# Summing weighted scan states in pairs with an adding DMA before TensorE transposes them

## The chip, the core and the metric

One NeuronCore of a Trainium2 chip. The metric is the device time of one execution in microseconds (us), the lowest being best; the kernel before was run three times.

## What is computed

x has 2 batches of 512 tokens with 256 channels. Each token is normalised to `xn`; the result is `x` plus a selective state-space layer of `xn` plus a mixture of experts of `xn`. The part that the change touches is the state-space layer:

```python
def step(h, inp):
    dA, bx, c = inp
    h = dA * h + bx
    y = jnp.einsum('bdn,bn->bd', h, c)
    return (h, y)
_, ys = jax.lax.scan(step, h0, (dA_t, BX_t, C_t))
y = jnp.moveaxis(ys, 0, 1) + D * x
...
C = jnp.einsum('tk,tke->te', routing_weights, jax.nn.one_hot(selected, E, dtype=x.dtype))
expert_out = jax.vmap(lambda wg, wu, wd: _swiglu(x, wg, wu, wd))(Wg, Wu, Wd)
moe_out = jnp.einsum('te,eth->th', C, expert_out)
out = (moe_out + jax.nn.sigmoid(x @ Wsg) * shared)
```

with 256 channels d, 16 states n, 8 experts of width 176 and a shared one of width 704. y is a sum over the 16 states n of h times c.

## The kernel before, in words

Tokens lie along the free axis and channels on the 128 partitions, in KC = 2 halves, for the scan; for the output, tokens lie on the partitions. Every engine's order is written out by hand, with semaphores between engines.

The scan goes in S = 32 steps, s = 16 b + n: one state n of one batch b, all 512 tokens at once. For each step SP loads one row of B and one of C, spread to all partitions (`bb`, `cc`, three buffers each); POOL multiplies it into `bx` (`drive`, L342, two buffers); ACT writes the decay exp(delta A) into PSUM (`decay`, L495); DVE runs the recurrence in place in PSUM (`scan`, L660) and multiplies by c into SBUF (`weigh_h`, L669), into slot s % 2 of `hc`. PE then transposes `hc` into the accumulator of the batch, adding it to what is there (`turn_y`, L857: 8 transposes of 128x128 a step). So the sum over n is made in PSUM, by PE. `weigh_h(s)` waits for `y_done`, that is for the transposes of step s - 2.

The feed-forward part goes in NF = 34 chunks k, each of 128 hidden columns of one batch, in a loop that runs beside the scan. PE computes `up(k)` and `gated(k)` (6 matmuls each, L803), `down(k - 1)` (L847) and then `turn_y(k - 1)`. ACT takes tanh of the gate (`tanh`, L505, tile `th`), DVE weighs the up half (`weigh_up`, L683, tile `qs`) and forms the gate (`silu`, L689, tile `ag`), POOL multiplies both (`hidden`, L356, tile `hid`), which `down(k)` reads. There is one PSUM bank for each of up and gate, so `up(k + 1)` waits for `qs(k)` and `gated(k + 1)` for `ag(k)`.

In its loop step k, DVE does, in this order: scan and weigh_h of s = k - 1 for both halves, `weigh_up(k)`, `silu(k)`. POOL does `drive(k)`, then in some steps `low_w` (the low part of the next weights, L323), `add_delta` (L361, k = 10, 11) or `make_u` (L367, k = 13, 15), then `hidden(k)`, and after it in odd steps from 17 to 31 `skip_mul` or `skip_add` (L374, L380). `low_w` stands in steps 1 to 4 and in the even steps from 12 to 28; a last one of half width stands in step 29. Below, ag(k) or hid(k) is the instruction of loop step k, scan(s) or hc(s) that of scan step s. PE's loop step k holds `up(k)`, `gated(k)`, `down(k - 1)` and the transposes.

At the end `finish(b)` (L708) adds the accumulator of batch b to the output rows, for b = 0 in step 33 and for b = 1 last.

Of the kernel before, what the change touches and what calls it, by code (L numbers as in the profile page):

```python
# [5 lines left out]
ALU = mybir.AluOpType  # L6
# [6 lines left out]
P = 128  # L13
NB = 2
L = 512
H = 256
KC = H // P
TB = L // P
NT = NB * TB
R = 64  # L20
N = 16
# [23 lines left out]
NF = len(FFN)  # L45
S = NB * N
WARM = 16


def whole(k):  # L50
# [16 lines left out]
DA, G, U, ACC = 0, 2, 3, 4  # L67


def build(nc, x, w, wproj, wdt, alog, dskip, consts, out):  # L70
    ctx = ExitStack()
    with ctx:
        def sb(name, shape, dt=F32):
            return ctx.enter_context(nc.sbuf_tensor(name, shape, dt))

        def sem(name):
            return ctx.enter_context(nc.semaphore(name))

        def sems(name, n):
            return [sem(f"{name}{k}") for k in range(n)]  # L80
# [20 lines left out]
        ident = con[:, 0:P]  # L101
# [19 lines left out]
        bb = sb("bb", [P, 3, L])  # L121
        cc = sb("cc", [P, 3, L])
        bx = sb("bx", [P, 2, KC, L])
        hc = sb("hc", [P, 2, KC, L])
        th = sb("th", [P, 2, L])
        ag = sb("ag", [P, 2, L])
        qs = sb("qs", [P, 2, L])
# [59 lines left out]
        scanned = sem("scanned")  # L187
        hc_ready = sem("hc_ready")
        y_done = sem("y_done")
        skip_ready = sem("skip_ready")  # L190
        y_final = sem("y_final")

# [18 lines left out]
        def acc(b):  # L211
            return ps[:, ACC + 2 * b:ACC + 2 * b + 2, :].rearrange("p a (j d) -> p (a j) d", d=H)
# [105 lines left out]
        @block.gpsimd  # L318
        def _(pool):
            def low_w(m):  # L320
                pool.wait_ge(wh_ready, m + 1)
                s, n = m % WS, columns(m)
                pool.tensor_tensor(wg_l[:, s, 0:n], w_r[:, s, 0:n], wg_h[:, s, 0:n].bitcast(F32), ALU.subtract)\  # L323
                    .then_inc(wl_ready, 1)

            def replicate(b):
                t = tiles(b)
                pool.wait_ge(gate_ready, b + 1)
                r = rep[:, b, :, :]
                pool.tensor_copy(r[:, :, 0:SHARED], rsum[:, t, 1:2].to_broadcast([P, TB, SHARED]))  # L330
                pool.tensor_copy(r[:, :, SHARED:P].rearrange("p t (e f) -> p t e f", e=E),
                                 gate[:, t, :, None].to_broadcast([P, TB, E, EACH])).then_inc(rep_ready, 1)

            def drive(s):
                b = s // N
                pool.wait_ge(b_in[s % 3], 16 * (s // 3 + 1))
                if s % N == 0:
                    pool.wait_ge(u_ready, KC * (b + 1))
                if s >= 2:
                    pool.wait_ge(scanned, KC * (s - 1))  # L340
                bs = bb[:, s % 3, :]
                pool.tensor_tensor(bx[:, s % 2, :, :], u[:, :, tokens(b)], bs[:, None, :].to_broadcast([P, KC, L]),  # L342
                                   ALU.mult).then_inc(bx_ready, KC)

            def drive_first():
                pool.wait_ge(b_in[0], 16)
                for kc in range(KC):
                    pool.wait_ge(u_ready, kc + 1)
                    pool.tensor_tensor(bx[:, 0, kc, :], u[half(0, kc)], bb[:, 0, :], ALU.mult).then_inc(bx_ready, 1)

            def hidden(k):
                pool.wait_ge(ag_ready, k + 1)
                pool.wait_ge(q_ready, k + 1)
                if k >= 2:
                    pool.wait_ge(down_done, k - 1)
                pool.tensor_tensor(units(hid, k), units(ag, k), units(qs, k), ALU.mult).then_inc(hid_ready, 1)  # L356

            def add_delta(kc):
                pool.wait_ge(soft_ready, KC + 1)
                pool.wait_ge(z_out, KC)  # L360
                pool.tensor_tensor(delta[half(1, kc)], delta[half(1, kc)], soft[:, kc, :], ALU.add)\  # L361
                    .then_inc(delta_ready, 1)

            def make_u(kc):
                pool.wait_ge(delta_ready, KC + kc + 1)
                pool.wait_ge(xnT_act, NB)
                pool.tensor_tensor(u[half(1, kc)], delta[half(1, kc)], xnT[half(1, kc)], ALU.mult).then_inc(u_ready, 1)  # L367

            def skip_mul(i):
                t = slice(2 * i, 2 * i + 2)  # L370
                if i == 0:
                    pool.wait_ge(dsk_in, 16)
                    pool.wait_ge(xnT_ps, NB)
                pool.tensor_tensor(xn[:, t, :], xn[:, t, :], dsk[:, None, :].to_broadcast([P, 2, H]), ALU.mult)\  # L374
                    .then_inc(pool_chain, 1)

            def skip_add(i):
                t = slice(2 * i, 2 * i + 2)
                pool.wait_ge(pool_chain, i + 1)
                pool.tensor_tensor(xt[:, t, :], xt[:, t, :], xn[:, t, :], ALU.add).then_inc(skip_ready, 1)  # L380

            pool.memset(warm[:, :], 0.0).then_inc(warm_ready, 1)  # L382
            pool.memset(eg[:, :, SM:SM + 1], 1.0)
            pool.memset(eg[:, :, SM + 1:], 0.0).then_inc(eg_set, 1)
            low_w(0)
            low_w(1)
            pool.wait_ge(nm_ready, NB)
            low_w(2)
            replicate(0)
            drive_first()  # L390
            hidden(0)
            for k in range(1, NF - 1):
                if k == 7:
                    replicate(1)
                if k < S:
                    drive(k)
                for m in range(3, CHUNKS):
                    if (m == k + 2 if m < WS else k == first_k(m) - 2):
                        low_w(m)
                if k in (10, 11):  # L400
                    add_delta(k - 10)
                if k in (13, 15):
                    make_u((k - 13) // 2)
                hidden(k)
                if 17 <= k <= 31 and k % 2:
                    i = (k - 17) // 4
                    if k % 4 == 1:
                        skip_mul(i)
                    else:
                        skip_add(i)  # L410
# [160 lines left out]
        def _(dve):  # L571
# [91 lines left out]
            def weigh_h(s, kc):  # L663
                dve.wait_ge(scanned, KC * s + kc + 1)
                if kc == 0:
                    dve.wait_ge(c_in[s % 3], 16 * (s // 3 + 1))
                    if s >= 2:
                        dve.wait_ge(y_done, s - 1)
                dve.tensor_tensor(hc[:, s % 2, kc, :], ps[:, DA + kc, :], cc[:, s % 3, :], ALU.mult)\  # L669
                   .then_inc(hc_ready, 1)  # L670

            def weigh_up(k):
# [24 lines left out]

            def finish(b):
                dve.wait_ge(skip_ready, 2 * NB)
                dve.wait_ge(y_done, N * (b + 1))  # L700
                last = max(k for k in range(NF) if FFN[k][1] == b)
                for k in range(2):
                    if last == NF - 1 and k == 0:
                        dve.wait_ge(down_half, 1)
                    else:
                        dve.wait_ge(down_done, last + 1)
                    t = slice(TB * b + 2 * k, TB * b + 2 * k + 2)
                    dve.tensor_tensor(xt[:, t, :], xt[:, t, :], acc(b)[:, 2 * k:2 * k + 2, :], ALU.add)\  # L708
                       .then_inc(y_final, 1)
# [40 lines left out]
        def _(pe):  # L750
# [80 lines left out]
            def down(k):  # L831
# [17 lines left out]
                                     start=first and j % 2 == 0, stop=True, skip_group_check=True)  # L849
                last.then_inc(down_done, 1)  # L850

            def turn_y(s):
                b = s // N
                for kc in range(KC):
                    pe.wait_ge(hc_ready, KC * s + kc + 1)
                    for j in range(TB):
                        last = pe.matmul(acc(b)[:, j, kc * P:(kc + 1) * P], hc[:, s % 2, kc, j * P:(j + 1) * P], ident,  # L857
                                         is_transpose=True, start=False, stop=True, skip_group_check=True)
                last.then_inc(y_done, 1)

            def wake(count):
# [20 lines left out]
            for k in range(2, 5):  # L882
                up(k)
                gated(k)
                down(k - 2)
                turn_y(k - 2)
            turn_x(1)
            down(3)
            turn_y(3)
            for k in range(5, NF):  # L890
                up(k)
                if whole(k):
                    gated(k)
                if k == 6:
                    turn_small(1)
                if k == 7:
                    turn_gates(1)
                    full_rank(1, 0)
                down(k - 1)
                if k - 1 < S:  # L900
                    turn_y(k - 1)
                if k == 5:
                    project_x(1)
                if k == 7:
                    full_rank(1, 1)
# [56 lines left out]
```

## Time and profile before

| what | value |
|---|---|
| median of 3 runs | 207.35 us (207.25 to 207.35) |
| the profiled execution | 207.37 us, its span 205.2 us |
| PE busy | 197.4 us, 96% of the span |
| DVE busy | 181.9 us, 89% |
| POOL busy | 155.4 us, 76% |
| ACT busy | 93.6 us, 46% |
| TensorE clock granted | full speed in all slices |
| main DMA queue | 25.86 MB, 39.2% of the 16 engines' time |

The span goes from the first to the last instruction of the profile; the execution's own time has 2.2 us more around it. Busy time is the sum of the stretches in which an engine has an instruction under way. Instructions of one engine overlap a little, so the distance from one start to the next is what an instruction costs its engine when nothing is waited for.

### The profile page before, as it was taken

To read this page: it belongs to the slowest core of one execution; us is meant where nothing else is said; L and a number is where in the kernel's file an instruction comes from. 1 tells how busy PE (TensorE), PEld (TensorE's weight loads), DVE (VectorE), ACT (ScalarE), POOL (GpSimd) and SP (SyncE) were. 2 spreads that over 40 slices of the span, in tenths; PEclk is the share of its full clock that TensorE was granted. 3 is DMA by queue.
4 is the path that set the end of the run, shared out by engine and by line. 5 is a ranking of instruction groups with operands and counts; after the bars stand their busy time and mean duration, and the time that the engine had idled before them with its cause. 6 is when DMAs were issued, how large, how long until landed. Compare 5 with 4: busy or idle time off the path is not lost.

```text
span 205.2 us, 3016 instructions
## 1 busy us (share of the span) xinstructions
PE 197.4 (96%) x994; PEld 160.4 (78%) x994; DVE 181.9 (89%) x265; ACT 93.6 (46%) x151; POOL 155.4 (76%) x106
## 2 busy tenths in 40 slices
PE   7699999999999999999999999999999999999983
PEld 2348788987877888888888888888888888888772
DVE  2889999999998799999999999999999999999962
ACT  2599855654266943434343433434343434433110
POOL 1145999986465689998888697979797979997420
PEclk9999999999999999999999999999999999999999
DMA  6915942333321547655533525163333233200033
GB/s 178 356 46 198 381 141 102 102 104 105 102 45 57 193 134 241 218 165 169 168 141 115 171 80 201 48 232 99 104 86 97 73 94 103 96 25 0 0 105 103
DMA packets 14761, 26.57 MB, mean 129 GB/s; under 512 B 1689, under 2 KB 4186, under 8 KB 14746
## 3 DMA queue, kind: packets, MB, share of 16 engines
q1 hardware_dynamic: 14202, 25.86, 39.2%
q10 hardware_dynamic: 544, 0.52, 0.7%
q8 instruction: 8, 0.13, 0.2%
q14 instruction: 7, 0.06, 0.1%
HBM read 24.93 MB, written 1.18 MB: 127 GB/s over the span
## 4 chain that ended last, share of the span: by engine, by line
PE 92%; DVE 4%; DMA 2%; issue 1%; ACT 0%; DVEq 0%
PE ps L803 45%; PE ps L847 28%; PE ps L857 14%; PE ps L784 2%; PE ps L774 2%; DMA xt<-x 2%; PE ps L763 1%; DVE stats L582 1%; DVE qs L683 1%; PE ps L797 0%; DVE proj L620 0%; PE ps L790 0%; DVE xnT L610 0%; DVE hid L696 0%; DVE xt L708 0%
## 5 line engine op out<-in xcount | busy, mean ns | idle before, releaser
L660 DVE TENSOR_TENSOR_SCAN ps<-ps,bx 128x512 f32<-128x512 f32 x64 | 78.2, 1223 | 0.0
L342 POOL TENSOR_TENSOR bx<-u,bb 128x1024 f32<-128x1024 f32 x31 | 74.3, 2398 | 0.0
L495 ACT ACTIVATE ps<-delta,A 128x512 f32<-128x512 f32 x64 | 44.3, 691 | 59.5 <-DVE hc L669 59.5
L847 PE MATMUL ps<-w_r,hid 128*128 128x256 f32 (+1 forms) x272 | 64.4, 379 | 0.6 <-DVE hid L696 0.6
L356 POOL TENSOR_TENSOR hid<-ag,qs 128x512 f32<-128x512 f32 (+1 forms) x33 | 42.2, 1280 | 25.8 <-DVE ag L689 25.5
L847 PEld LDWEIGHTS ps<-w_r,hid 128*128 128x128 f32 (+1 forms) x272 | 51.2, 189 | 9.8 <-issue 1.8
L803 PE MATMUL ps<-xh,wg_h 128*128 128x512 f32 x132 | 56.1, 425 | 0.3 <-DVE qs L683 0.2
L803 PE MATMUL ps<-xl,wg_h 128*128 128x512 f32 x132 | 52.0, 394 | 0.0
L803 PE MATMUL ps<-xh,wg_l 128*128 128x512 f32 x132 | 52.0, 394 | 0.0
L669 DVE TENSOR_TENSOR hc<-ps,cc 128x512 f32<-128x512 f32 x64 | 44.3, 692 | 2.2
L505 ACT ACTIVATE th<-ps 128x512 f32<-128x512 f32 (+1 forms) x34 | 20.2, 594 | 34.0 <-PE ps L803 33.8
L857 PE MATMUL ps<-con,hc 128*128 128x128 f32 x256 | 33.2, 273 | 0.0
L857 PEld LDWEIGHTS ps<-con,hc 128*128 128x128 f32 x256 | 29.9, 141 | 3.5 <-issue 0.3
L689 DVE SCALAR_TENSOR_TENSOR ag<-th,ps 128x512 f32<-128x512 f32 (+1 forms) x34 | 23.3, 685 | 9.4 <-ACT th L505 9.4
L803 PEld LDWEIGHTS ps<-xh,wg_h 128*128 128x128 f32 x132 | 24.8, 188 | 6.0 <-issue 1.6
L803 PEld LDWEIGHTS ps<-xh,wg_l 128*128 128x128 f32 x132 | 24.8, 188 | 6.1
L323 POOL TENSOR_TENSOR wg_l<-w_r,wg_h 128x512 fp32r<-128x512 f32 (+1 forms) x17 | 21.2, 1249 | 10.8 <-ACT wg_h L441 9.5
L803 PEld LDWEIGHTS ps<-xl,wg_h 128*128 128x128 f32 x132 | 24.9, 189 | 5.0 <-issue 0.7
L683 DVE TENSOR_TENSOR qs<-ps,cb 128x512 f32<-128x512 f32 x32 | 21.8, 680 | 0.2 <-ACT cb L482 0.2
L441 ACT ACTIVATE wg_h<-w_r 128x512 fp32r<-128x512 f32 (+1 forms) x17 | 10.3, 606 | 0.0
L863 PE MATMUL ps<-warm 128*128 128x512 bf16 x22 | 6.7, 456 | 1.3 <-POOL warm L382 1.3
L582 DVE BATCH_NORM_STATS2 stats<-xt 128x6 f32<-128x256 f32 x8 | 3.0, 418 | 4.0 <-DMA xt<-x 4.0
(74 smaller groups left out, 88.3 us busy)
## 6 DMA issues: line engine op xcount, KB each, us to landing
bb<-rows SPq DMA_DIRECT2D x32, 256.0 KB, 3.8
cc<-rows SPq DMA_DIRECT2D x32, 256.0 KB, 3.5
w_r<-w SPq DMA_DIRECT2D x17, 384.0 KB, 3.4
out<-xt SPq DMA_DIRECT2D x3, 256.0 KB, 2.4
xt<-x SPq DMA_DIRECT2D x1, 512.0 KB, 5.2
xt<-x SPq DMA_DIRECT2D x1, 256.0 KB, 3.2
xt<-x ACTq DMA_DIRECT2D x1, 256.0 KB, 3.7
out<-xt ACTq DMA_DIRECT2D x1, 256.0 KB, 2.2
```

Of the source, the lines that this page charges most:

```text
L323: pool.tensor_tensor(wg_l[:, s, 0:n], w_r[:, s, 0:n], wg_h[:, s, 0:n].bitcast(F32), ALU.subtract)\
L342: pool.tensor_tensor(bx[:, s % 2, :, :], u[:, :, tokens(b)], bs[:, None, :].to_broadcast([P, KC, L]), ALU.mult).then_inc(bx_ready, KC)
L356: pool.tensor_tensor(units(hid, k), units(ag, k), units(qs, k), ALU.mult).then_inc(hid_ready, 1)
L495: act.activation(ps[:, DA + kc, :], delta[:, kc, tokens(b)], ACT.Exp, scale=A[:, kc * N + n:kc * N + n + 1]).then_inc(dA_ready, 1)
L505: act.activation(units(th, k), gate_rows(k), ACT.Tanh, scale=0.5).then_inc(th_ready, 1)
L660: dve.tensor_tensor_scan(ps[:, DA + kc, :], ps[:, DA + kc, :], bx[:, s % 2, kc, :], 0.0, ALU.mult, ALU.add).then_inc(scanned, 1)
L669: dve.tensor_tensor(hc[:, s % 2, kc, :], ps[:, DA + kc, :], cc[:, s % 3, :], ALU.mult)\
L683: dve.tensor_tensor(units(qs, k), up_rows(k), weight, ALU.mult).then_inc(q_ready, 1)
L689: dve.scalar_tensor_tensor(units(ag, k), units(th, k), 1.0, gate_rows(k), ALU.add, ALU.mult)\
L803: last = pe.matmul(ps[:, bank, :], gate_up(wt, m, part * KC + kc), xs[:, kc, tokens(b)], start=kc == 0 and k == 0, stop=kc == KC - 1 and k ...
L847: last = pe.matmul(acc(b)[:, j, :], units(hid, k)[:, j * P:(j + 1) * P], w_r[0:rows_used, m % WS, 2 * KC * P:], start=first and j % 2 == 0 ...
L857: last = pe.matmul(acc(b)[:, j, kc * P:(kc + 1) * P], hc[:, s % 2, kc, j * P:(j + 1) * P], ident, is_transpose=True, start=False, stop=Tru ...
```

## The change

The `hc` tile gets four slots instead of two (HS = 4). Steps go in pairs: for p = 0 to 14 (PAIRS = 15) POOL issues, once steps 2p and 2p + 1 are weighed, a DMA from slot 2p % 4 to slot (2p + 1) % 4 that adds to what stands there. It is issued in POOL's loop step 2p + 2, ahead of `hidden`. PE waits for it (`summed`) and transposes the sum alone (`turn_pair`), in its loop step 2p + 4 (pair 0 just ahead of step 5). Steps 30 and 31 are transposed by themselves, as before. `weigh_h(s)` now waits for `pair_done`, that is for the transpose of the pair that last used its slot.

```diff
+PAIRS = S // 2 - 1
+HS = 4
...
-        hc = sb("hc", [P, 2, KC, L])
+        hc = sb("hc", [P, HS, KC, L])
...
+        summed = sems("summed", 2)
+        pair_done = sem("pair_done")
...
+            def add_pair(p):
+                pool.wait_ge(hc_ready, KC * 2 * (p + 1))
+                pool.dma_start(hc[:, (2 * p + 1) % HS, :, :], hc[:, 2 * p % HS, :, :], accum_op=ALU.add)\
+                    .then_inc(summed[p % 2], 16)
+
...
+                if k % 2 == 0 and k // 2 <= PAIRS:
+                    add_pair(k // 2 - 1)
                 hidden(k)
...
-                    if s >= 2:
-                        dve.wait_ge(y_done, s - 1)
-                dve.tensor_tensor(hc[:, s % 2, kc, :], ps[:, DA + kc, :], cc[:, s % 3, :], ALU.mult)\
+                    if s >= HS:
+                        dve.wait_ge(pair_done, s // 2 - 1)
+                dve.tensor_tensor(hc[:, s % HS, kc, :], ps[:, DA + kc, :], cc[:, s % 3, :], ALU.mult)\
                    .then_inc(hc_ready, 1)
...
-                dve.wait_ge(y_done, N * (b + 1))
+                dve.wait_ge(pair_done, N // 2 if b == 0 else PAIRS)
+                if b:
+                    dve.wait_ge(y_done, 2)
...
+            def turn(s, kc):
+                b = s // N
+                for j in range(TB):
+                    last = pe.matmul(acc(b)[:, j, kc * P:(kc + 1) * P], hc[:, s % HS, kc, j * P:(j + 1) * P], ident,
+                                     is_transpose=True, start=False, stop=True, skip_group_check=True)
+                return last
+
+            def turn_pair(p):
+                pe.wait_ge(summed[p % 2], 16 * (p // 2 + 1))
+                for kc in range(KC):
+                    last = turn(2 * p + 1, kc)
+                last.then_inc(pair_done, 1)
+
             def turn_y(s):
-                b = s // N
                 for kc in range(KC):
                     pe.wait_ge(hc_ready, KC * s + kc + 1)
-                    for j in range(TB):
-                        last = pe.matmul(acc(b)[:, j, kc * P:(kc + 1) * P], hc[:, s % 2, kc, j * P:(j + 1) * P], ident,
-                                         is_transpose=True, start=False, stop=True, skip_group_check=True)
+                    last = turn(s, kc)
                 last.then_inc(y_done, 1)
...
                 down(k - 2)
-                turn_y(k - 2)
             turn_x(1)
             down(3)
-            turn_y(3)
+            turn_pair(0)
...
                 down(k - 1)
-                if k - 1 < S:
+                if k % 2 == 0 and k // 2 - 2 < PAIRS:
+                    turn_pair(k // 2 - 2)
+                if 2 * PAIRS <= k - 1 < S:
                     turn_y(k - 1)
```

POOL's order before, from hidden(17) to hidden(19); L323 is `low_w`, L342 `drive`, L356 `hidden`, L374 and L380 the two skip steps:

```order
L356 TENSOR_TENSOR hid<-ag,qs 128x512 [waits down_done,q_ready,ag_ready]
L374 TENSOR_TENSOR xn<-xn,dsk 128x512 [waits xnT_ps,dsk_in]
L342 TENSOR_TENSOR bx<-u,bb 128x1024 [waits scanned,b_in0]
L323 TENSOR_TENSOR wg_l<-w_r,wg_h 128x512 [waits wh_ready]
L356 TENSOR_TENSOR hid<-ag,qs 128x512 [waits down_done,q_ready,ag_ready]
L342 TENSOR_TENSOR bx<-u,bb 128x1024 [waits scanned,b_in1]
L356 TENSOR_TENSOR hid<-ag,qs 128x512 [waits down_done,q_ready,ag_ready]
```

The same place now; L329 is `low_w`, L348 `drive`, L362 `hidden`, L366 the adding DMA, L385 and L391 the skip steps:

```order
L362 TENSOR_TENSOR hid<-ag,qs 128x512 [waits down_done,q_ready,ag_ready]
L385 TENSOR_TENSOR xn<-xn,dsk 128x512 [waits xnT_ps,dsk_in]
L348 TENSOR_TENSOR bx<-u,bb 128x1024 [waits scanned,b_in0]
L329 TENSOR_TENSOR wg_l<-w_r,wg_h 128x512 [waits wh_ready]
L366 DMA hc<-hc 128x1024 [waits hc_ready]
L362 TENSOR_TENSOR hid<-ag,qs 128x512 [waits down_done,q_ready,ag_ready]
L348 TENSOR_TENSOR bx<-u,bb 128x1024 [waits scanned,b_in1]
L362 TENSOR_TENSOR hid<-ag,qs 128x512 [waits down_done,q_ready,ag_ready]
```

One row is new: the DMA issue between `low_w` and `hidden` of the even step. Nothing else moved.

PE's order before, around the end of step 9; L803 is `gated` and then `up`, L847 `down`, L857 the transposes of one step:

```order
L847 MATMUL ps<-w_r,hid 128x256 [waits hid_ready,w_in1]
L847 MATMUL ps<-w_r,hid 128x256 x3
L857 MATMUL ps<-con,hc 128x128 [waits hc_ready]
L857 MATMUL ps<-con,hc 128x128 x3
L857 MATMUL ps<-con,hc 128x128 [waits hc_ready]
L857 MATMUL ps<-con,hc 128x128 x3
L803 MATMUL ps<-xh,wg_h 128x512 [waits q_ready,wl_ready,xl_ready]
```

PE's order now, the end of step 9, and behind the "..." that of step 10; L818 is `gated` and then `up`, L862 `down`, L870 the transposes:

```order
L862 MATMUL ps<-w_r,hid 128x256 [waits hid_ready,w_in1]
L862 MATMUL ps<-w_r,hid 128x256 x3
L818 MATMUL ps<-xh,wg_h 128x512 [waits q_ready,wl_ready,xl_ready]
...
L862 MATMUL ps<-w_r,hid 128x256 [waits hid_ready,w_in2]
L862 MATMUL ps<-w_r,hid 128x256 x3
L870 MATMUL ps<-con,hc 128x128 [waits summed1]
L870 MATMUL ps<-con,hc 128x128 x7
L818 MATMUL ps<-xh,wg_h 128x512 [waits q_ready,wl_ready,xl_ready]
```

In odd steps `down` is now followed at once by `up` of the next step. In even steps the eight transposes follow `down` as before, but wait for the adding DMA instead of DVE.

## Rows read from the trace of the kernel before

**Rows 1.** The page: busy time by engine, and the lines of the chain that ended last

```profile
PE 197.4 (96%) x994; PEld 160.4 (78%) x994; DVE 181.9 (89%) x265; ACT 93.6 (46%) x151; POOL 155.4 (76%) x106
...
PE ps L803 45%; PE ps L847 28%; PE ps L857 14%; PE ps L784 2%; PE ps L774 2%; DMA xt<-x 2%; PE ps L763 1%; DVE stats L582 1%; DVE qs L683 1%; PE ps L797 0%; DVE proj L620 0%; PE ps L790 0%; DVE xnT L610 0%; DVE hid L696 0%; DVE xt L708 0%
```

**Rows 2.** Chain in order of time: start us, us, what

```profile
102.68 1.73 PE ps L847 x8
104.40 0.87 PE ps L857 x8
105.28 2.79 PE ps L803 x12
...
131.37 0.87 PE ps L857 x8
...
190.24 3.04 PE ps L803 x12
```

**Rows 3.** DVE's timeline: start us, us, engine, line, operation, [idle before it, releaser]

```profile
36.79 1.22 DVE L660 TENSOR_TENSOR_SCAN ps<-ps,bx 128x512 f32<-128x512 f32 x1
...
65.59 0.69 DVE L689 SCALAR_TENSOR_TENSOR ag<-th,ps 128x512 f32<-128x512 f32 x1 [0.84 <-ACT th L505]
...
72.04 0.69 DVE L689 SCALAR_TENSOR_TENSOR ag<-th,ps 128x512 f32<-128x512 f32 x1 [1.44 <-ACT th L505]
...
76.98 0.68 DVE L689 SCALAR_TENSOR_TENSOR ag<-th,ps 128x512 f32<-128x512 f32 x1
...
81.90 0.68 DVE L689 SCALAR_TENSOR_TENSOR ag<-th,ps 128x512 f32<-128x512 f32 x1
...
103.34 0.69 DVE L689 SCALAR_TENSOR_TENSOR ag<-th,ps 128x512 f32<-128x512 f32 x1 [0.38 <-ACT th L505]
...
105.21 0.69 DVE L669 TENSOR_TENSOR hc<-ps,cc 128x512 f32<-128x512 f32 x1
...
190.02 1.22 DVE L660 TENSOR_TENSOR_SCAN ps<-ps,bx 128x512 f32<-128x512 f32 x1
```

**Rows 4.** POOL's timeline, the same columns

```profile
33.28 2.40 POOL L342 TENSOR_TENSOR bx<-u,bb 128x1024 f32<-128x1024 f32 x1
...
66.36 1.28 POOL L356 TENSOR_TENSOR hid<-ag,qs 128x512 f32<-128x512 f32 x1 [2.23 <-DVE ag L689]
...
72.81 1.28 POOL L356 TENSOR_TENSOR hid<-ag,qs 128x512 f32<-128x512 f32 x1 [2.82 <-DVE ag L689]
...
76.41 1.28 POOL L361 TENSOR_TENSOR delta<-delta,soft 128x512 f32<-128x512 f32 x1
77.73 1.29 POOL L356 TENSOR_TENSOR hid<-ag,qs 128x512 f32<-128x512 f32 x1
...
116.12 1.30 POOL L374 TENSOR_TENSOR xn<-xn,dsk 128x512 f32<-128x512 f32 x1
117.38 2.39 POOL L342 TENSOR_TENSOR bx<-u,bb 128x1024 f32<-128x1024 f32 x1
119.72 1.28 POOL L323 TENSOR_TENSOR wg_l<-w_r,wg_h 128x512 fp32r<-128x512 f32 x1
120.95 1.28 POOL L356 TENSOR_TENSOR hid<-ag,qs 128x512 f32<-128x512 f32 x1
122.19 2.40 POOL L342 TENSOR_TENSOR bx<-u,bb 128x1024 f32<-128x1024 f32 x1
125.69 1.27 POOL L356 TENSOR_TENSOR hid<-ag,qs 128x512 f32<-128x512 f32 x1 [1.09 <-DVE ag L689]
```

**Rows 5.** ACT's timeline around step 8

```profile
64.96 0.60 ACT L505 ACTIVATE th<-ps 128x512 f32<-128x512 f32 x1 [1.12 <-PE ps L803]
...
71.43 0.58 ACT L505 ACTIVATE th<-ps 128x512 f32<-128x512 f32 x1
```

**Rows 6.** SP's timeline, one issue; the page's DMA queue and one load's landing

```profile
102.76 0.43 SPq L260 DMA_DIRECT2D bb<-rows  x1
...
q1 hardware_dynamic: 14202, 25.86, 39.2%
...
xt<-x SPq DMA_DIRECT2D x1, 512.0 KB, 5.2
```

## The prediction

> **What bounds the kernel now.** I read the page first. PE is busy 96% of the span and DVE 89% [rows 1]; the chain that ended last runs over PE for 92%, in matmuls of three kinds: the up and gate products (L803), the down products (L847) and the transposes of the weighted states (L857, 14%) [rows 1]. So I went to the chain in order of time: in the steady part a step is 2.79 (L803) + 1.73 (L847) + 0.87 (L857) = 5.39 us, one after the other with nothing between them, and up and gate of step 32 begin at 190.24, behind ag(31) [rows 2]. DVE's timeline says how close the next bound is: with no wait ag(10) to ag(11) takes 81.90 - 76.98 = 4.92 us [rows 3]. Up to step 7 it waits for almost nothing; ag(8) is the first to wait for th, 0.84, and a typical step after it waits 0.38 [rows 3]. POOL's timeline is the third view: in the second half it sits still for only 1.09 us in two steps, and in even steps its hid starts with no wait at all, after ag is done [rows 4].
>
> **PE.** A step's transpose goes from 32 to 17 times (15 pairs and steps 30, 31). 15 x 0.87 = 13.1 us leave PE. Two steps then take 2 x 5.39 - 0.87 = 9.91 us, 4.96 a step. The place counts: up to step 7 DVE is the bound, so the turns removed before step 6 give nothing (PE anyway waits for xl and qs there). The turn of step 6 (in PE's step 7) is the first that lies on the path: gated(8), th(8) and ag(8) come 0.84 earlier (DVE's own wait there, [rows 3]). ACT then holds th(9) back: two activations and two table loads stand between th(8) at 64.96 and th(9) at 71.43 [rows 5], so the whole piece moves by the same 0.87 and no further: ag(9) 72.04 - 0.87 = 71.17, hid(9) 72.81 - 0.87 = 71.94 [rows 4]. At the end one transpose is added: in PE's step 32 turn_pair(14) stands beside turn_y(31), behind ag(31), where PE is the path: +0.87.
>
> **DVE** keeps all its instructions. From ag(9) at 71.17 its 22 steps to ag(31) need 22 x 4.92 = 108.2, so scan(31), which begins at 190.02 now [rows 3], cannot begin before 71.17 + 108.2 + 0.6 + 0.1 (the small wait before qs(31)) = 180.1. PE alone would allow 190.24 - 12 x 0.87 = 179.8 (12 turns fewer from step 7 to 31). The new wait for pair_done is for a turn that PE runs in step s itself, one step later than y_done demanded. From the end of gated(s) the turn needs 1.73 + 0.87 = 2.60 us, weigh_h(s) comes 105.21 - 102.68 = 2.53 after it where PE is the bound [rows 2, 3], and later wherever DVE or POOL is; I cost the wait at nothing.
>
> **POOL** gets 15 DMA issues, in steps 2, 4 .. 30, each ahead of hid. Let X be POOL's time for one. What stands behind it is hid (for PE's down), then drive (for the next scan). Up to step 8 there is room: drive(3) ends at 35.68 and its scan starts at 36.79, 1.1 us later (the same holds for 4 and, per issue, 5), and hid(8) waits 2.23 [rows 3, 4]. From hid(9) on there is none. POOL's own work from hid(9) to the end of drive(30), from start to start [rows 4]: 21 hid x 1.24 = 26.0; 21 drive x 2.34 = 49.1 (+0.1 to the end of the last); 2 add_delta x 1.32 = 2.6; 9 low_w x 1.23 + one of half width, by estimate 0.7 = 11.8; 2 make_u of the same width x 1.28 = 2.6; 7 skip steps x 1.26 = 8.8. Sum 101.0, plus ten issues (steps 10 to 28). drive(30) ends at 71.94 + 101.0 + 10X = 172.9 + 10X. scan(30) starts there, and scan(31) one DVE step later (4.92 + 0.1; the issue of step 30 hides in it): **scan(31) at 178.0 + 10X**, and not before 180.1. Over two steps this is 9.70 + X for POOL against 9.91 for PE and 9.84 for DVE: with any X over 0.2 POOL is the new bound.
>
> **X.** The trace has no DMA issued by POOL. The nearest from below is SP's issue of a 256 KB transfer over 128 partitions, 0.43 us [rows 6]; from above, POOL's own pass over 128x512, 1.28, or in the worst case one over 128x1024, 2.40 [rows 4]. POOL is the engine that must do it, so its own rows are nearer than SP's; the list for 128 partitions of 4 KB is still less than 512 elements in each. I take 1.0. Ends: 0.43 gives scan(31) at 182.3, that is -7.7 + 0.87 = -6.9; 2.40 gives 202.0 and, with the room of steps 2 and 4 exceeded twice by 1.3, 204.6: +15.5. With X = 1.0: 188.0 - 190.02 + 0.87 = **-1.15 us**. Break-even is X = 1.12. The profiled execution took 207.37 us (span 205.2, 2.2 around it), which is the median of the runs, 207.35, within 0.02. 207.37 - 1.15 = **206.2**.
>
> The Trainium skill, page "DMA: Bandwidth & Descriptors", section "Latency and other measured facts", puts the first byte of a DMA issued by GpSimd at about 1 us, which it lays to the cores writing the descriptors, and that of one issued by SP or ACT at 0.6. Taking these for X is an estimate by that page: 1.0 gives the same 206.2, 0.6 would give 202.2. No run here shows either.
>
> **The transfer itself.** Issued ahead of hid(18) (120.95), it is wanted by PE's turn of step 20, at 131.37 in the chain less the 0.87 of the turn that goes: 9.5 us [rows 2, 4]. A 512 KB load lands in 5.2 [rows 6]. An adding one reads both sides; from below 5.2, from above twice that, 10.4. I take the lower half, as the queue takes only 39% of the engines' time [rows 6], and cost it at nothing; past 9.5 PE waits, and past about 11.5 the loop from hc over the sum and the turn to hc two pairs later lengthens. Queue: 25.86 MB took 39.2% of 205.2 = 80 us; 15 x 0.5 MB more is 24 us, 49 if both reads count: 51 to 63% in all. bb, cc and w_r are asked for three or more steps ahead, so they hide.
>
> **Rivals.** (A) The forecast: X from 0.85 to 1.15, POOL bounds, 204.7 to 207.7. Chance 0.40. (B) The issue is cheap, X under 0.85: PE's saving comes through until DVE stops it. For it: POOL's small operations and SP's issue are short. At 0.43, 200.5; at the floor of 180.1, 207.37 - 9.9 + 0.87 = 198.3. Chance 0.23. (C) The issue costs more than PE gives back, X over 1.15: POOL's hid and drive come late, scan waits for bx, and the time is over 207.7; at 1.24 it is 208.6, at 1.5 212. For it: POOL is a software engine, and every pass over 512 columns costs 1.27 or more. It decides at X = 1.12. One way to it: the descriptors are held up until a running DVE instruction lets go, up to one scan of 1.22, on average half of it: X = 1.6, 213. Against: POOL's passes over 128x512 take 1.27 to 1.30 whatever DVE does beside them [rows 4]. The Trainium skill, page "SBUF — State Buffer", section "SBUF: two separate sides", states this lock for DVE instructions in a two-port mode; every DVE instruction of these steps reads PSUM. Chance of C 0.29, 0.06 of it for the hold. (D) The sum lands too late for the turn: PE waits at L870, over 11.5 us a pair grows by half of what is over. At 14: 12 pairs x 1.25 = +15. Chance 0.08. That the change doesn't do what it says is no rival: the transposes go in any case.
>
> **The numbers.** What a measurement can tell from no change is about 0.2%, 0.4 us; faster by more than that needs X under 1.07. That is B and two thirds of A: 0.23 + 0.26 = 0.49. Within 0.2%: X from 1.07 to 1.16, 0.09. Slower: C, D and the rest of A: 0.29 + 0.08 + 0.05 = 0.42. The likeliest is A, at 206.2; its own range is 204.7 to 207.7. The range for 8 in 10 goes from X = 0.43 (200.5) to X = 1.5 (212.5 with the early steps' loss); outside are the cheap end of B (0.06), the dear end of C and most of D (0.14).
>
> **What would show it.** PE: 17 x 8 transposes, chain share of L857's successor near 7%. POOL busy without a gap from hid(9) to drive(31) but for the issues; gaps of X behind low_w in even steps; scan(k) waiting for bx on DVE in place of ag for th. If th waits remain and POOL idles, X was small (B). If PE waits at the transpose for the DMA, it is D. If DVE waits at weigh_h for PE, my zero for pair_done was wrong. Wrong at the root would be a POOL that goes on with its next pass while descriptors are being written: X would be near 0 whatever the transfer costs.

## The result and the profile after

The changed kernel takes 204.88 us (204.87 to 205.09) against 207.30 us: a ratio of 0.9887, 95% interval 0.9875 to 0.9898. It is 2.4 us faster. 206.2 was forecast, a gain of 1.15: the direction and the range hold, the size does not, it is half of what came.

The page of the changed kernel, engines and DMA queues, then two groups (line, engine, operation, out<-in, count | busy, mean ns of one | idle before it, releaser); L348 is `drive`, L362 `hidden`, L366 the adding DMA, L673 `scan`, L870 the transposes:

```profile
PE 188.9 (93%) x874; PEld 147.0 (72%) x874; DVE 180.9 (89%) x265; ACT 94.2 (46%) x151; POOL 167.6 (83%) x121
...
q1 hardware_dynamic: 14202, 25.86, 40.5%
q0 software_dynamic: 2160, 7.87, 20.6%
...
L673 DVE TENSOR_TENSOR_SCAN ps<-ps,bx 128x512 f32<-128x512 f32 x64 | 78.3, 1223 | 5.6 <-POOL bx L348 5.6
...
L870 PE MATMUL ps<-con,hc 128*128 128x128 f32 x136 | 17.6, 274 | 0.0
...
hc<-hc POOLq DMA_DIRECT2D x15, 512.0 KB, 6.0
```

PE has 120 transposes fewer and is busy 8.5 us less than in [rows 1]. DVE's wait for th is nearly gone (1.2 us in all) and scan now waits for `bx`, 5.6 us in ten times, where before it never waited for POOL. So the bound has moved from PE to POOL. The sum itself lands in 6.0 us and its queue adds 20.6% of the DMA engines' time.

POOL's timeline, around step 10, 12, 14 and 16, and over the pair 19 and 20 (start us, us, engine, line, operation):

```profile
75.39 1.29 POOL L372 TENSOR_TENSOR delta<-delta,soft 128x512 f32<-128x512 f32 x1
76.62 0.86 POOL L366 DMA_DIRECT2D hc<-hc  x1
77.22 1.59 POOL L362 TENSOR_TENSOR hid<-ag,qs 128x512 f32<-128x512 f32 x1
...
86.86 1.15 POOL L366 DMA_DIRECT2D hc<-hc  x1
87.47 1.87 POOL L362 TENSOR_TENSOR hid<-ag,qs 128x512 f32<-128x512 f32 x1
...
97.72 2.19 POOL L362 TENSOR_TENSOR hid<-ag,qs 128x512 f32<-128x512 f32 x1
...
107.95 2.47 POOL L362 TENSOR_TENSOR hid<-ag,qs 128x512 f32<-128x512 f32 x1
...
122.86 1.64 POOL L362 TENSOR_TENSOR hid<-ag,qs 128x512 f32<-128x512 f32 x1
124.11 1.63 POOL L391 TENSOR_TENSOR xt<-xt,xn 128x512 f32<-128x512 f32 x1
125.36 2.71 POOL L348 TENSOR_TENSOR bx<-u,bb 128x1024 f32<-128x1024 f32 x1
127.69 1.61 POOL L329 TENSOR_TENSOR wg_l<-w_r,wg_h 128x512 fp32r<-128x512 f32 x1
128.92 1.21 POOL L366 DMA_DIRECT2D hc<-hc  x1
129.53 1.93 POOL L362 TENSOR_TENSOR hid<-ag,qs 128x512 f32<-128x512 f32 x1
130.78 3.00 POOL L348 TENSOR_TENSOR bx<-u,bb 128x1024 f32<-128x1024 f32 x1
133.37 1.66 POOL L362 TENSOR_TENSOR hid<-ag,qs 128x512 f32<-128x512 f32 x1
```

This is where X is read. From the issue to the start of hid it is 0.61 us (128.92 to 129.53). But that is not all of it: a hid takes 1.28 before the first issue of a busy stretch, 1.59 after one, 1.87 after two, 2.19 after three, 2.47 after four, while the starts stay 1.25 apart. Read so, part of POOL falls 0.30 behind with each issue, and stays behind until POOL has a pause. Measured that way, X is 0.61 + 0.30 = 0.91. The starts of a pair without it come to 1.25 + 1.25 + 2.33 + 1.23 + 1.25 + 2.33 = 9.64, and 9.64 + 0.91 = 10.55, against 133.37 - 122.86 = 10.51 measured. Behind drive(21), which needs 2.33, hid(21) could start at 133.11 and starts at 133.37: POOL's starts show a hole of 0.26. The part that lags has none, since drive(21) ends at 133.78 and hid(21), 1.25 later, at 135.03.

DVE's timeline at the same pair and at the end:

```profile
123.36 1.23 DVE L673 TENSOR_TENSOR_SCAN ps<-ps,bx 128x512 f32<-128x512 f32 x1 [0.58 <-POOL bx L348]
...
133.88 1.23 DVE L673 TENSOR_TENSOR_SCAN ps<-ps,bx 128x512 f32<-128x512 f32 x1 [0.59 <-POOL bx L348]
...
186.67 1.22 DVE L673 TENSOR_TENSOR_SCAN ps<-ps,bx 128x512 f32<-128x512 f32 x1
```

drive(21) ends at 130.78 + 3.00 = 133.78 and scan(21) starts at 133.88, having waited 0.59. scan(31) starts at 186.67; in [rows 3] it was 190.02. From there to the end of the span it is 16.0 us now and was 15.2: the 0.87 of the transpose added at the end. -3.35 + 0.87 = -2.48 is the whole difference of the two spans (205.2 and 202.7).

### The profile page after: what moved, and what is told of

The parts are those of the page before. It is cut to its first block and busy times, and to the rows that moved or that the text cites. A ratio compares the mean times of both kernels' runs of the same rounds, so it can differ in the third digit from the quotient of the medians.

```text
span 202.7 us, 2792 instructions
## 1 busy us (share of the span) xinstructions
PE 188.9 (93%) x874; PEld 147.0 (72%) x874; DVE 180.9 (89%) x265; ACT 94.2 (46%) x151; POOL 167.6 (83%) x121
## 3 DMA queue, kind: packets, MB, share of 16 engines
q1 hardware_dynamic: 14202, 25.86, 40.5%
q0 software_dynamic: 2160, 7.87, 20.6%
## 5 line engine op out<-in xcount | busy, mean ns | idle before, releaser
L348 POOL TENSOR_TENSOR bx<-u,bb 128x1024 f32<-128x1024 f32 x31 | 86.6, 2795 | 0.0
L673 DVE TENSOR_TENSOR_SCAN ps<-ps,bx 128x512 f32<-128x512 f32 x64 | 78.3, 1223 | 5.6 <-POOL bx L348 5.6
L862 PE MATMUL ps<-w_r,hid 128*128 128x256 f32 (+1 forms) x272 | 65.4, 384 | 5.5 <-POOL hid L362 4.5
L362 POOL TENSOR_TENSOR hid<-ag,qs 128x512 f32<-128x512 f32 (+1 forms) x33 | 55.9, 1695 | 9.5 <-DVE ag L702 9.5
L862 PEld LDWEIGHTS ps<-w_r,hid 128*128 128x128 f32 (+1 forms) x272 | 50.3, 190 | 18.5 <-issue 11.8
L818 PE MATMUL ps<-xh,wg_h 128*128 128x512 f32 x132 | 57.0, 432 | 1.6 <-POOL wg_l L329 0.7
L818 PE MATMUL ps<-xh,wg_l 128*128 128x512 f32 x132 | 52.2, 396 | 0.0
L818 PE MATMUL ps<-xl,wg_h 128*128 128x512 f32 x132 | 52.1, 395 | 0.0
L329 POOL TENSOR_TENSOR wg_l<-w_r,wg_h 128x512 fp32r<-128x512 f32 (+1 forms) x17 | 26.1, 1534 | 10.7 <-ACT wg_h L454 9.4
L818 PEld LDWEIGHTS ps<-xh,wg_h 128*128 128x128 f32 x132 | 24.9, 189 | 8.7 <-issue 4.1
L818 PEld LDWEIGHTS ps<-xh,wg_l 128*128 128x128 f32 x132 | 24.8, 188 | 5.9
L818 PEld LDWEIGHTS ps<-xl,wg_h 128*128 128x128 f32 x132 | 24.9, 189 | 5.3 <-issue 0.7
L366 POOL DMA_DIRECT2D hc<-hc x15 | 18.0, 1201 | 0.6 <-DVE hc L682 0.6
L870 PE MATMUL ps<-con,hc 128*128 128x128 f32 x136 | 17.6, 274 | 0.0
L870 PEld LDWEIGHTS ps<-con,hc 128*128 128x128 f32 x136 | 15.7, 141 | 2.2 <-DMA hc<-hc 0.4
```

Source lines behind the costliest of these rows:

```text
L366: pool.dma_start(hc[:, (2 * p + 1) % HS, :, :], hc[:, 2 * p % HS, :, :], accum_op=ALU.add)\
L673: dve.tensor_tensor_scan(ps[:, DA + kc, :], ps[:, DA + kc, :], bx[:, s % 2, kc, :], 0.0, ALU.mult, ALU.add).then_inc(scanned, 1)
L818: last = pe.matmul(ps[:, bank, :], gate_up(wt, m, part * KC + kc), xs[:, kc, tokens(b)], start=kc == 0 and k == 0, stop=kc == KC - 1 and k ...
L862: last = pe.matmul(acc(b)[:, j, :], units(hid, k)[:, j * P:(j + 1) * P], w_r[0:rows_used, m % WS, 2 * KC * P:], start=first and j % 2 == 0 ...
```

## Experiments

Each was timed beside the kernel before on the same chip (207.2 to 207.35 us). P is the theory that POOL's own time for the issues bounds.

**e1, no DMA.** 

```diff
-                if k % 2 == 0 and k // 2 <= PAIRS:
-                    add_pair(k // 2 - 1)
...
-                pe.wait_ge(summed[p % 2], 16 * (p // 2 + 1))
+                pe.wait_ge(hc_ready, KC * 2 * (p + 1))
```

> The changed kernel without the adding DMA: PE waits for DVE directly and transposes only the odd state of each pair, so the even states 0 to 28 are left out of the output. Theory P (POOL's own time for the 15 issues, X = 0.86 us each, is what bounds from step 9 on): with X = 0 DVE's floor is reached, 198.3 us, and POOL shows waits for ag again. Rival F (PE's later turn and the wait for pair_done, or PE itself, holds the time, not POOL): 204.5 to 205.

200.54 us. F, by which PE's order or its new waits hold the time, falls: without the issues 4.3 us go, with PE's order and the slots unchanged. But the floor of 198.3 is missed by 2.2 as well. DVE's and then POOL's timeline of this run:

```profile
120.55 0.68 DVE L700 SCALAR_TENSOR_TENSOR ag<-th,ps 128x512 f32<-128x512 f32 x1
125.47 0.68 DVE L700 SCALAR_TENSOR_TENSOR ag<-th,ps 128x512 f32<-128x512 f32 x1
126.29 1.23 DVE L671 TENSOR_TENSOR_SCAN ps<-ps,bx 128x512 f32<-128x512 f32 x1 [0.15 <-POOL bx L348]
...
130.63 0.68 DVE L700 SCALAR_TENSOR_TENSOR ag<-th,ps 128x512 f32<-128x512 f32 x1
```

```profile
121.30 1.30 POOL L362 TENSOR_TENSOR hid<-ag,qs 128x512 f32<-128x512 f32 x1 [0.36 <-DVE ag L700]
122.56 1.30 POOL L391 TENSOR_TENSOR xt<-xt,xn 128x512 f32<-128x512 f32 x1
123.82 2.37 POOL L348 TENSOR_TENSOR bx<-u,bb 128x1024 f32<-128x1024 f32 x1
```

One step of DVE takes 4.92 and the next 5.16. ag(19) ends at 121.23; hid, skip and drive follow each other on POOL and drive(20) ends at 126.19; the scan that needs it waits. From the start of ag(19) to the end of drive(20) it is 5.64; DVE is ready for that scan after 4.92 + 0.60 = 5.52. This row of three behind ag is what DVE waits for, although POOL still has pauses. e6 tests it.

**e2, the same transfer from SP.** A plain copy in SP's queue behind `load_c`, POOL issues nothing.

```diff
+            def copy_pair(p):
+                sp.wait_ge(hc_ready, KC * 2 * (p + 1))
+                sp.dma_start(hc[:, (2 * p + 1) % HS, :, :], hc[:, 2 * p % HS, :, :]).then_inc(summed[p % 2], 16)
...
+                if k % 2 == 0 and k // 2 <= PAIRS:
+                    copy_pair(k // 2 - 1)
```

> The same 512 KB from slot to slot at the same place, but as a plain copy issued by SP, so that the odd state is overwritten by the even one (odd states 1 to 29 are left out). The bytes written, the turn's wait and the slots stay; only POOL's issue goes. Theory P: 198.3 to 199.5. Rival T (the transfer, by its traffic beside the loads or by its landing ahead of the turn, holds the time): 204 to 205, since it still runs.

200.46 us, the same as with no transfer at all (e1), and above the expected 199.5 for the reason that e1 showed. T, by which the transfer itself holds the time, falls for a plain copy of this size: 512 KB for each pair, landing in 5.3 us, cost nothing that can be measured. What the adding itself does on the DMA engines was not parted from POOL here; e3 bears on it.

**e3, an eighth of the bytes.**

```diff
-                pool.dma_start(hc[:, (2 * p + 1) % HS, :, :], hc[:, 2 * p % HS, :, :], accum_op=ALU.add)\
+                pool.dma_start(hc[:, (2 * p + 1) % HS, 0, 0:P], hc[:, 2 * p % HS, 0, 0:P], accum_op=ALU.add)\
```

> The adding DMA moves 128 columns of the first half (64 KB) instead of 1024 (512 KB); the rest of the even states is left out. Theory P with a price per issue (P-fixed): still about 0.86 us of POOL for each, 204.9 within 0.5. Theory P with a price by bytes: X of 0.4 or less, 200 to 201. Rival T: 198.3 to 199.5, as the transfer is an eighth.

205.06 us: no faster, though the transfer now lands in 3.8 us instead of 6.0. POOL's timeline of this run:

```profile
129.03 1.25 POOL L366 DMA_DIRECT2D hc<-hc  x1
129.64 1.96 POOL L362 TENSOR_TENSOR hid<-ag,qs 128x512 f32<-128x512 f32 x1
```

The issue is 0.61 ahead of hid as before, and the hid of the busy stretch grow as before (1.59, 1.88, 2.15, 2.45). The price does not go by bytes. With that the traffic of the adding transfer is out as well, both as a load on the DMA engines and as what makes POOL's passes longer.

**e4, a second issue.**

```diff
+                if p:
+                    pool.wait_ge(spare_in, 16 * p)
+                pool.dma_start(spare[:, :], con[:, 0:P]).then_inc(spare_in, 16)
```

> One more small DMA (64 KB, plain, into a spare tile) is issued by POOL behind each adding one. Theory P: ten more issues of 0.86 between steps 10 and 28, and the room of steps 2 and 4 is exceeded: 213.5 to 215. Rival T: 64 KB more beside 512 adds less than 0.5: 204.9 to 205.4. Rival F: 204.9.

211.57 us, 6.7 more than the change. The direction is P's and no other theory's, the size was taken too high. POOL's timeline of this run:

```profile
121.78 1.83 POOL L370 DMA_DIRECT2D hc<-hc  x1
122.36 1.82 POOL L374 DMA_DIRECT2D spare<-con  x1
122.93 2.55 POOL L364 TENSOR_TENSOR hid<-ag,qs 128x512 f32<-128x512 f32 x1
```

The second one costs 0.57, ten of them 5.7 us in the bound stretch. The other 1.0 lies ahead of it: two issues exceed the room of 1.1 in step 2, and scan(3) waits 0.41 for bx. The rest of it can't be read here, because the profiled execution took 212.26, 0.7 more than the median, and loses 1.7 before hid(9). PE's timeline of the same execution:

```profile
39.65 3.49 PE L870 MATMUL ps<-w_r,hid 128*128 128x256 f32 x8 [1.72 <-POOL hid L364]
```

PE stood still for 1.72 us, waiting for hid(3). From 40 to 43 us the granted clock is then 0.50, the lower of the two levels (1.2 GHz), and these eight down matmuls take 3.49 us where the change has 1.97. So in this execution the issues cost time by PE's clock too; in the other three its mean is 0.996 to 1.0.

The second issue is a plain transfer, the first an adding one, and the hid grow by 0.30 for the two together (1.59, 1.88, 2.17, 2.48), as they did for the adding one alone. Whether the 0.30 belongs to the adding was the next question.

**e5, a plain copy from POOL.**

```diff
-                pool.dma_start(hc[:, (2 * p + 1) % HS, :, :], hc[:, 2 * p % HS, :, :], accum_op=ALU.add)\
+                pool.dma_start(hc[:, (2 * p + 1) % HS, :, :], hc[:, 2 * p % HS, :, :])\
```

> The changed kernel with the DMA still issued by POOL, but as a plain copy: the odd state is overwritten by the even one (odd states 1 to 29 are left out). Theory L (the list of an adding transfer is the longer one, and two of POOL's cores fall 0.3 us behind with each): an issue costs 0.6 instead of 0.91, ten of them give back 3 us: 201.5 to 202.5. Rival: adding and plain cost POOL the same: 204.9 within 0.3.

202.19 us, as L has it, by which an adding issue costs POOL more than a plain one. POOL's timeline of this run:

```profile
127.85 0.59 POOL L366 DMA_DIRECT2D hc<-hc  x1
128.46 1.31 POOL L362 TENSOR_TENSOR hid<-ag,qs 128x512 f32<-128x512 f32 x1
```

The issue takes 0.59, hid stands 0.61 behind it, and every hid takes 1.28 to 1.32 again: no part of POOL falls behind. So 0.61 is the price of an issue of 128 rows, and 0.30 that of its being an adding one. (204.88 - 202.19) / 10 issues = 0.27.

**e6, no DMA and the skip steps first.** On top of e1:

```diff
-                hidden(k)
                 if 17 <= k <= 31 and k % 2:
...
+                hidden(k)
```

> The kernel without the DMA (even states 0 to 28 are left out), and the skip steps of the odd steps 17 to 31 ahead of hidden instead of behind it. Theory C (what kept the kernel without DMA at 200.5 instead of 198.3 is that hid, skip and drive stand in a row between ag and the scan that needs drive, 5.15 against DVE's 4.92, seven times): seven times 0.23 come back, 198.7 to 199.1. Rival: something else holds the floor (PE, a load): 200.5.

198.49 us. Theory C, the row behind ag, holds: 2.05 us come back, a little more than the 1.6 of seven steps. DVE takes 4.92 to 4.96 in every step from 9 to 30 and the forecast floor of 198.3 is there.

**e7, the change with the skip steps first.** The same edit on the change itself.

> The change as given, and only the skip steps of steps 17 to 31 ahead of hidden instead of behind it. Output complete. Theory P (two of POOL's cores have no pause: 9.64 + 0.91 = 10.55 a pair, whatever the order): 204.9 within 0.3. Theory C alone (the row hid, skip, drive bounds the change too): 0.2 a pair less in seven pairs, 203.3 to 203.7.

204.87 us, no change at all, as P has it. POOL's timeline of this run:

```profile
123.01 2.64 POOL L362 TENSOR_TENSOR hid<-ag,qs 128x512 f32<-128x512 f32 x1
124.26 3.72 POOL L348 TENSOR_TENSOR bx<-u,bb 128x1024 f32<-128x1024 f32 x1
...
133.28 2.90 POOL L362 TENSOR_TENSOR hid<-ag,qs 128x512 f32<-128x512 f32 x1
```

The starts of a pair are 10.27 apart here, 0.24 less than in the change, but hid takes 2.64 and in the next pair 2.90: its ends are 10.53 apart, so what starts earlier ends no earlier. From there on hid of the odd steps stays near 2.90, and the starts too are 10.5 apart:

```profile
143.82 2.89 POOL L362 TENSOR_TENSOR hid<-ag,qs 128x512 f32<-128x512 f32 x1
...
154.33 2.90 POOL L362 TENSOR_TENSOR hid<-ag,qs 128x512 f32<-128x512 f32 x1
```

This run tells a bound by POOL's total from a bound by the row behind ag. In the change it is the total.

**m1, most pairs.** Pairs 6, 9 and 12 are left to `turn_y`. Each entry below is POOL's step of the issue, the odd state that takes the sum, and PE's step of the turn.

```diff
+GROUPS = [(2, [1], [4]), (4, [3], [6]), (6, [5], [8]), (8, [7], [10]), (10, [9], [12]), (12, [11], [14]), (16, [15], [18]), (18, [17], [20]), (22, [21], [24]), (24, [23], [26]), (28, [27], [30]), (30, [29], [32])]
```

> Pairs 6, 9 and 12 are not summed; their steps are transposed one by one as before. Theory P (POOL 9.64 + 0.91 a pair, PE 9.91; unsummed POOL 9.64, PE 10.78): over three pairs both come to 30.7, 10.24 each instead of 10.52, so 2 to 3 us less than the change as given: 202 to 203. If the engines have no slack to even out between neighbouring pairs: each unsummed pair runs at PE's 10.78 and the kernel is slower than the change, 205 to 206.

206.39 us, 1.5 slower than the change: the even mixture does not come about. PE's and DVE's timelines of this run:

```profile
96.88 1.91 PE L888 MATMUL ps<-con,hc 128*128 128x128 f32 x16
```

```profile
102.25 0.69 DVE L722 SCALAR_TENSOR_TENSOR ag<-th,ps 128x512 f32<-128x512 f32 x1 [1.04 <-ACT th L538]
```

In step 14 the sum of pair 5 and the single step 13 are turned one behind the other, 1.91 us, and ag waits 1.04 for th; the same happens twice more, with 0.94 and 0.95. These three waits, 2.9 us, are more than the loss, so it is put down to the place of the turns. That is not shown: a version with the turns spread was not tried.

**m3, one DMA for two pairs.** Eight slots; the output is complete.

```diff
+HS = 8
...
+                odd = GROUPS[g][1]
...
+                lo = (odd[0] - 1) % HS
+                pairs = hc[:, lo:lo + 2 * len(odd), :, :].rearrange("p (i two) kc l -> p i two (kc l)", two=2)
+                pool.dma_start(pairs[:, :, 1, :], pairs[:, :, 0, :], accum_op=ALU.add).then_inc(summed[g % 4], 16)
```

> One adding DMA for two pairs (1 MB, slots 0 and 2 onto 1 and 3), issued every four steps for steps 0 to 23, with eight slots, and the sums turned three and four steps on; pairs 12 to 14 as in the change. Output complete. Theory P with a price per issue: POOL's time a pair is 9.64 + 0.46 = 10.1, about 0.42 less than now, in six to eight pairs: 201.5 to 202.5. With a price by bytes: 204.9. If the transfer of 1 MB lands too late for its turn: over 205.

204.40 us, 0.5 less than the change, where 2.4 to 3.4 less were expected. POOL's timeline of this run:

```profile
126.81 1.29 POOL L346 TENSOR_TENSOR wg_l<-w_r,wg_h 128x512 fp32r<-128x512 f32 x1
128.03 1.20 POOL L386 DMA_DIRECT2D hc<-hc  x1
128.81 1.74 POOL L379 TENSOR_TENSOR hid<-ag,qs 128x512 f32<-128x512 f32 x1
```

With 256 rows the issue is 0.78 ahead of hid, and hid takes 0.42 to 0.46 more: 1.2, not 0.91. So there is a part by rows after all, about 0.3 for the second 128 rows (the rows of e3 were as many as those of the change, only shorter). POOL's own sum is then (2 x 9.64 + 1.2) / 2 = 10.24 a pair, and 10.5 was measured (on DVE, scans two pairs apart start at 111.97 and 132.96). Once in two pairs hid waits 0.5 for ag, so POOL is not the bound by its total here.

**m4, m3 with the skip steps first.**

> One adding DMA for two pairs as before, and the skip steps ahead of hidden. Output complete. With 256 rows in a transfer the issue was seen at 0.77 + 0.42, so POOL's own sum is (2 x 9.64 + 1.2) / 2 = 10.24 a pair against 10.5 measured for the fours with the skip behind hidden. Theory C (the row hid, skip, drive makes the difference): 0.2 to 0.26 a pair, 202.8 to 203.6. Rival (the fours lose elsewhere): 204.4.

203.53 us, 0.9 less. DVE's timeline of this run:

```profile
132.70 1.23 DVE L693 TENSOR_TENSOR_SCAN ps<-ps,bx 128x512 f32<-128x512 f32 x1 [0.67 <-POOL bx L365]
...
153.19 1.23 DVE L693 TENSOR_TENSOR_SCAN ps<-ps,bx 128x512 f32<-128x512 f32 x1 [0.72 <-POOL bx L365]
```

Two pairs now take 20.49, 10.25 each, which is POOL's own sum. So with POOL's total lower, the row behind ag had become the bound in m3.

**m5, POOL relieved.** The eight skip passes go from POOL to ACT (four activations) and PE (16 transposes). The output is complete.

```diff
-        dsk = sb("dsk", [P, H])
+        dsk = sb("dsk", [P, KC])
+        sk = sb("sk", [P, NB, KC, L])
...
+                act.activation(sk[:, b, kc, :], xnT[half(b, kc)], ACT.Identity, scale=dsk[:, kc:kc + 1])\
+                   .then_inc(skip_ready, 1)
...
+                        pe.matmul(acc(b)[:, j, kc * P:(kc + 1) * P], sk[:, b, kc, j * P:(j + 1) * P], ident,
+                                  is_transpose=True, start=False, stop=True, skip_group_check=True)
```

> The change, and the skip product D*x taken off POOL: ACT scales the transposed x by D, a channel's factor being one per partition there, and PE transposes it into the accumulator like two more states, in steps 9 and 11 (16 transposes, 1.74 us of PE); POOL's eight skip passes go. Output complete. Theory P: POOL needs 9.64 - 1.25 + 0.91 = 9.3 a pair, less than PE's 9.91 and DVE's 9.84, so the floor of the kernel without DMA is reached (198.5) plus what of the 1.74 lies open: 198.5 to 200.3. If POOL were not the bound of the change: 204.9 to 206.6.

200.49 us, ratio 0.9672 (0.9658 to 0.9687): 4.4 less than the change, the best complete version, 0.2 above what was expected. DVE's timeline of this run:

```profile
122.31 0.68 DVE L707 SCALAR_TENSOR_TENSOR ag<-th,ps 128x512 f32<-128x512 f32 x1
127.23 0.68 DVE L707 SCALAR_TENSOR_TENSOR ag<-th,ps 128x512 f32<-128x512 f32 x1
132.15 0.68 DVE L707 SCALAR_TENSOR_TENSOR ag<-th,ps 128x512 f32<-128x512 f32 x1
```

From ag(18) to ag(30) DVE runs at its own 4.92, with all 15 adding DMAs in place. What is above 198.5 lies almost all between ag(11) and ag(18): 36.29 us, where seven steps of 4.92 make 34.44. The largest piece is scan(17), which waits for drive(17): before step 17 POOL had no skip pass to lose, and it is behind there as in the change.

```profile
113.06 1.23 DVE L678 TENSOR_TENSOR_SCAN ps<-ps,bx 128x512 f32<-128x512 f32 x1 [0.61 <-POOL bx L349]
```

**m6, the same move in the kernel before.** PE has 16 transposes more, POOL eight passes less, and nothing is summed in pairs.

> The same move of the skip product made to the kernel before. Output complete. Theory P: PE is the bound there and POOL has room, so it only costs: 207.3 + 1.74, of which step 9's part may hide in ACT's table loads: 208.1 to 209.1. If POOL held the kernel before as well: under 207.

209.31 us, ratio 1.0100 (1.0083 to 1.0117). Relieving POOL is worth -4.4 us after the change and +2.0 before it. That is the plainest sign of which engine bounds each.

## Why the prediction was wrong, step by step

**The step that failed is X.** It stands ten times in the sum for scan(31). The mechanism round it was right: POOL becomes the bound, and the time goes by ten times the price of an issue (e4: 0.57 more by the rows, 5.7 of the 6.7 us; e5: 0.30 less by the rows, 2.7 us). Taken from the rows of SP and of POOL's passes, X was set to 1.0; it is 0.91 (0.61 + 0.30, in the changed kernel and e5). POOL's passes were also summed a little high. The stretch of the sum, from hid(9) to the end of drive(30), in the changed kernel:

```profile
71.82 1.28 POOL L362 TENSOR_TENSOR hid<-ag,qs 128x512 f32<-128x512 f32 x1 [2.80 <-DVE ag L702]
...
178.42 2.96 POOL L348 TENSOR_TENSOR bx<-u,bb 128x1024 f32<-128x1024 f32 x1
```

It takes 109.6 us where 111.1 was forecast with X at 1.0. Ten issues at 0.91 are 0.9 of the difference, the passes the other 0.6 (100.5 against 101.1). Of these 0.6 the starts of the passes account for 0.3; the rest is not placed, and would put X at 0.88. With both, scan(31) comes at 178.0 - 0.6 + 9.1 = 186.5, measured 186.67, and the change at -2.6, measured -2.4. So the miss of 1.3 us is 0.9 from X and 0.6 from the passes, less 0.2 that came back, and beside a forecast gain of only 1.15 that doubled it. X's own range, 0.85 to 1.15, held what was measured; the single number of 1.0 did not.

Two figures of the prediction do not follow from its own terms, and neither moved the forecast. The terms make 9.65 for POOL's two steps, not 9.70. X = 1.5 gives 212.0 with the early steps' loss, not 212.5.

**The floor was wrong too, though it never came to bear.** It was taken as DVE's steps in a row, 198.3. It is 200.5 with POOL's order as it is: ag, hid, skip and drive in a row take 5.64, and DVE is back for the next scan after 5.52 (e1, and e6, which puts it right). I had summed what each engine needs and had not followed the one row that goes from DVE over POOL to DVE. Rival B's upper gain was too large by 2.2 for this reason.

**Right were:** PE's 0.87 for a turn and the 15 of them; that the early steps give nothing, ag(8) at 64.61 (forecast 65.59 less 0.84 to 0.87) and ag(9) at 71.05 (forecast 71.17), held by ACT; the +0.87 at the end (0.86); the room of steps 2 and 4, which e4 exceeds; the DMA queues, 40.5 + 20.6 = 61% against 51 to 63; the cost of zero for the transfer, which lands in 6.0 us at the median and once keeps PE waiting, 0.4 us; and that of pair_done, which DVE waits for once, 0.24 us in step 9.

**Two signs came otherwise.** The transposes were to keep near 7% of the chain that ended last; they have 1%, as that chain now runs over POOL (19%) and DVE (18%). And POOL does go on while an adding DMA is being issued: the issue at 76.62 is recorded until 77.48 and hid starts at 77.22. The prediction took this for a sign that X is near 0. But what lies beside the next pass is paid later, as the growing hid show.

**The rivals.** B, X under 0.85, did not come, nor C, X over 1.15. The hold of C, descriptors kept back while a DVE instruction runs, is not seen: the issue is 0.60 to 0.61 ahead of hid in all of steps 10 to 28, whatever part of a scan lies beside it. That is what the Trainium skill, page "SBUF — State Buffer", section "SBUF: two separate sides", would have for a DVE that runs no two-port operation; no run here had one beside these issues. D, the sum landing too late, did not come: PE waits for it once, 0.4 us, and an adding transfer that lands 2.2 us sooner gains nothing (e3).

Of the first byte at 1 us by the page "DMA: Bandwidth & Descriptors" of the Trainium skill, no row shows the first byte itself. As a price for POOL it would have been too high, as mine was: the rows have 0.61 for a plain transfer and 0.91 for an adding one.

## What to carry to other kernels

Before work is moved off the busiest engine, sum what the receiving engine does in one period of the loop, to a tenth of a us: here 9.64 of 9.91 was taken, so a DMA issue of 0.91 gave back 0.64 of the 0.87 that PE saved in a pair. A DMA issued by POOL is not free for POOL: relieve it first (m5: 200.49 against 204.88). And look for rows that cross engines, with their order on each: a floor by sums alone may not be reachable until such a row is reordered (e1 to e6: 2 us).

## What the runs showed of the hardware

A DMA issued by POOL over 128 rows of SBUF holds POOL's next pass for 0.61 us, whether a row has 512 bytes or 4096 (e3 and the change; 0.74 for the first one of the run, 0.57 for the second of two in e4). An adding one costs 0.30 more, in another shape: the next pass starts on time and ends later, so that its recorded duration grows by 0.30 with each issue (1.28, 1.59, 1.87, 2.19, 2.47, in e7 up to 2.96, where it stays) until POOL pauses. With 256 rows it is 0.78 and 0.42 to 0.46. The Trainium skill, page "GPSIMD Engine Reference", section "When to use GPSIMD", has a pair of the engine's cores write the descriptors, one for reads, one for writes. That these two lag behind the others would give such rows, an adding transfer having more reads to list; the trace does not tell cores apart, so this stays an inference. A POOL duration is therefore no measure of a pass where POOL issues adding DMAs: the distance of starts, and the end at the next pause, are.
